# Causal attention: later value sums and exchanged PSUM banks

### Which function is being tuned?

```python
# layer 0 feed-forward is itself an attention block and a mixture of experts;
# the attention that the change touches (b = 32 sequences, t = 256, 16 heads of 8):
def mla_attention(x, Wq, Wdkv, Wuk, Wuv, Wo, ln_g, ln_b):
...
    scores = jnp.einsum('bhqd,bhkd->bhqk', q, k) / np.sqrt(HEAD_DIM)
    causal = jnp.tril(jnp.ones((t, t), dtype=bool))
    scores = jnp.where(causal, scores, -jnp.inf)
    attn = jax.nn.softmax(scores, axis=-1)
    out = jnp.einsum('bhqk,bhkd->bhqd', attn, v).transpose(0, 2, 1, 3).reshape(b, t, D_MODEL)
    return out @ Wo.T
```

### Which lines change?

For the causal stage the second pass writes pairs 0 to 3 to banks 0, 1, 1, 0 of `exp_ring` (before: 0, 0, 1, 1), and the sums of the two pair groups go to rings 1 and 0 (before: 0 and 1). TensorE now issues a unit's pairs 0 and 1 before the sums of pairs 2 and 3 of the unit before, and pairs 2 and 3 before the sums of pairs 0 and 1. The waits are set to match: sums may only write a ring when the exponential that reads it is done. ScalarE's order follows. The plain stages keep their order, but for the first `turn_max`.

```diff
--- before.py
+++ after.py
@@ -689,6 +689,9 @@
 
             return k % 2 == 1 and past(j * RING + k - 2)
 
+        EXP_AT = (0, 1, 1, 0) if causal else (0, 0, 1, 1)
+        SUM_AT = (1, 0) if causal else (0, 1)
+
         def max_place(k, p):
 
             return (0, 1, 1, 0)[p] if k % 2 == 0 else (1, 0, 1, 0)[p]
@@ -789,10 +792,51 @@
                 u = j * RING + k
                 pe.wait_ge(msplit, u + 1)
                 for t in range(TT):
-                    i = nc.tensor.matmul(exp_ring[1][0:4 * UP, 1, t * P:(t + 1) * P],
+                    i = nc.tensor.matmul(exp_ring[SUM_AT[1]][0:4 * UP, 1, t * P:(t + 1) * P],
                                          msp[:, k % 2, t, :, :, :].rearrange("p x r q -> p (x r q)"),
                                          m.ident16[:, :], start=True, stop=True, tile_position=(0, 0))
                 i.then_inc(mturned, 1)
+
+            def place_for_scores2(j, k, p):
+
+                u = j * RING + k
+                n = u * UP + p
+                if causal:
+                    if p == 0 and past(u):
+                        pe.wait_ge(exp_done, u * UP)
+                    if p == 1 and past(u):
+                        pe.wait_ge(u_out, u * 2 - 1)
+                        if has_output(j, k):
+                            pe.wait_ge(ot_out, j * BATCHES + (k - 1) // 2)
+                    if p == 2:
+                        pe.wait_ge(exp_done, n)
+                    if p == 3:
+                        if past(u):
+                            pe.wait_ge(u_out, u * 2)
+                        if has_unit(j, k, 1):
+                            pe.wait_ge(mrow_ready, u + 2)
+                else:
+                    if p == 0 and past(u):
+                        pe.wait_ge(u_out, u * 2 - 1)
+                        if has_output(j, k):
+                            pe.wait_ge(ot_out, j * BATCHES + (k - 1) // 2)
+                    if p == 2:
+                        if past(u):
+                            pe.wait_ge(u_out, u * 2)
+                        if has_unit(j, k, 1):
+                            pe.wait_ge(mrow_ready, u + 2)
+                    if p % 2:
+                        pe.wait_ge(exp_done, n)
+
+            def place_for_values(j, k, qd):
+
+                u = j * RING + k
+                if causal and qd == 0:
+                    pe.wait_ge(exp_done, u * UP + 3)
+                elif causal and (not isinstance(j, int) or u + 1 < UNITS):
+                    pe.wait_ge(exp_done, u * UP + UP + 1)
+                elif causal:
+                    pe.wait_ge(exp_done, UNITS * UP)
 
             def scores2(j, k, p):
 
@@ -800,20 +844,8 @@
                 n = u * UP + p
                 if p == 0:
                     pe.wait_ge(mrow_in[k], (j + 1) * (MROW_DMAS * 16))
-                    if past(u):
-                        pe.wait_ge(u_out, u * 2 - 1)
-                    if has_output(j, k):
-                        pe.wait_ge(ot_out, j * BATCHES + (k - 1) // 2)
-                elif p == 1:
-                    pe.wait_ge(exp_done, n)
-                elif p == 2:
-                    if past(u):
-                        pe.wait_ge(u_out, u * 2)
-                    if has_unit(j, k, 1):
-                        pe.wait_ge(mrow_ready, u + 2)
-                else:
-                    pe.wait_ge(exp_done, n)
-                place = exp_ring[(0, 0, 1, 1)[p]]
+                place_for_scores2(j, k, p)
+                place = exp_ring[EXP_AT[p]]
                 for kt in range(TT):
                     for x in range(2):
                         q0 = P if causal and kt else 0
@@ -827,7 +859,8 @@
 
                 u = j * RING + k
                 pe.wait_ge(masked if causal else exp_done, u * UP + 2 * qd + 2)
-                place = exp_ring[qd][:, 0, 0:T]
+                place_for_values(j, k, qd)
+                place = exp_ring[SUM_AT[qd]][:, 0, 0:T]
                 for kt in range(TT):
                     q0 = P if causal and kt else 0
                     for g in range(QUAD):
@@ -857,8 +890,9 @@
                 pe.wait_ge(t_read, j * BATCHES + k // 2)
                 if not has_unit(j, k, 0):
                     pe.wait_ge(exp_done, UNITS * UP)
+                    pe.wait_ge(u_out, UNITS * 2 - 1)
                 for t in range(TT):
-                    i = nc.tensor.transpose(exp_ring[0][:, 1, t * P:(t + 1) * P], o[:, t, :], m.ident[:, :])
+                    i = nc.tensor.transpose(exp_ring[SUM_AT[0]][:, 1, t * P:(t + 1) * P], o[:, t, :], m.ident[:, :])
                 i.then_inc(ot_ready, 1)
 
             def output(j, k):
@@ -879,7 +913,8 @@
                 for p in range(UP):
                     place_for_scores1(0, k - 2, p)
                     scores1(0, k, p)
-            turn_max(0, 0)
+                    if (k, p) == (1, 1):
+                        turn_max(0, 0)
             pe.wait_ge(w_in, 16)
 
             def step(j, k):
@@ -897,27 +932,31 @@
                 next_scores(0)
                 if here:
                     scores2(j, k, 0)
+                    if causal:
+                        scores2(j, k, 1)
                 if behind:
                     values(jj, kk, 1)
                 if has_unit(j, k, 1):
                     if not behind:
                         pe.wait_ge(mrow_ready, 1)
+                        if causal:
+                            pe.wait_ge(exp_done, 1)
                     turn_max(j + (k + 1) // RING, (k + 1) % RING)
                 next_scores(1)
                 if here:
-                    scores2(j, k, 1)
+                    scores2(j, k, 2 if causal else 1)
                 if has_normalize(j, k):
                     turn_values(j, k)
                 if not even:
                     next_scores(2)
                 if here:
-                    scores2(j, k, 2)
+                    scores2(j, k, 3 if causal else 2)
                 next_scores(2 if even else 3)
                 if here:
                     values(j, k, 0)
                 if has_normalize(j, k):
                     turn_heads(j, k)
-                if here:
+                if here and not causal:
                     scores2(j, k, 3)
                 if even:
                     next_scores(3)
@@ -1035,7 +1074,7 @@
                 if past(u - 1):
 
                     act.wait_ge(mrow_in[(k - 2) % RING], (j + 1 - (k < 2)) * (MROW_DMAS * 16))
-                nc.scalar.activation(mrow[:, k % 2, :], exp_ring[1][0:4 * UP, 1, 0:T], ACT.Copy)\
+                nc.scalar.activation(mrow[:, k % 2, :], exp_ring[SUM_AT[1]][0:4 * UP, 1, 0:T], ACT.Copy)\
                     .then_inc(mrow_ready, 1)
 
             def exps(j, k, p):
@@ -1043,7 +1082,7 @@
                 act.wait_ge(st_ready, n + 1)
                 if p % 2 == 0 and past(n - UP + 1):
                     act.wait_ge(pv_done, (j * RING + k) * 2 + p // 2 - 1)
-                nc.scalar.activation(prob[:, p, :, 0:SW], exp_ring[(0, 0, 1, 1)[p]][:, :, 0:SW], ACT.Exp, scale=SCALE)\
+                nc.scalar.activation(prob[:, p, :, 0:SW], exp_ring[EXP_AT[p]][:, :, 0:SW], ACT.Exp, scale=SCALE)\
                     .then_inc(exp_done, 1)
 
             def keep_values(j, k, qd):
@@ -1051,7 +1090,7 @@
                 act.wait_ge(pv_done, u * 2 + qd + 1)
                 if k % 2 == 0 and qd == 0 and past(u):
                     act.wait_ge(t_ready, j * BATCHES + k // 2)
-                nc.scalar.activation(usb[:, 2 * (k % 2) + qd, :], exp_ring[qd][:, 0, 0:T], ACT.Copy).then_inc(u_out, 1)
+                nc.scalar.activation(usb[:, 2 * (k % 2) + qd, :], exp_ring[SUM_AT[qd]][:, 0, 0:T], ACT.Copy).then_inc(u_out, 1)
 
             def keep_heads(j, k):
 
@@ -1059,7 +1098,7 @@
                 act.wait_ge(ot_ready, b + 1)
                 if past(b):
                     act.wait_ge(proj_ready, b)
-                nc.scalar.activation(oT[:, :], exp_ring[0][:, 1, 0:T], ACT.Copy).then_inc(ot_out, 1)
+                nc.scalar.activation(oT[:, :], exp_ring[SUM_AT[0]][:, 1, 0:T], ACT.Copy).then_inc(ot_out, 1)
 
             rows(0, 0)
 
@@ -1069,17 +1108,23 @@
                 here = has_unit(j, k, 0)
                 if here:
                     exps(j, k, 0)
+                    if causal:
+                        exps(j, k, 1)
                 if past(s) and has_unit(j, k, -1):
                     keep_values(jj, kk, 1)
                 if has_unit(j, k, 1):
                     rows(j + (k + 1) // RING, (k + 1) % RING)
-                if here:
+                if here and causal:
+                    exps(j, k, 2)
+                    exps(j, k, 3)
+                elif here:
                     exps(j, k, 1)
                     exps(j, k, 2)
+                if here:
                     keep_values(j, k, 0)
                 if has_normalize(j, k):
                     keep_heads(j, k)
-                if here:
+                if here and not causal:
                     exps(j, k, 3)
             steps(act, step)
 

```

### What did one profiled run look like?

How to read it: one execution, slowest core, us unless ns; L and a number is a source line. 1 busy time by engine, 2 the same in 40 slices (tenths; PEclk the granted TensorE clock), 3 DMA queues, 4 the chain that set the end, 5 groups by cost and what they waited for, 6 DMA issues and landing times. The chain is left out here.

```text
span 2422.3 us, 58271 instructions
## 1 busy us (share of the span) xinstructions
PE 1782.1 (74%) x18220; PEld 1159.1 (48%) x18220; DVE 1604.6 (66%) x3058; ACT 1334.2 (55%) x2447; POOL 792.8 (33%) x1492
## 2 busy tenths in 40 slices
PE   3749989985589688888855099366499998852897
PEld 2424444444467455555534088233244444441786
DVE  6549899987856477777744023599699999753232
ACT  3538888883323366666631044277488888820343
POOL 5510000002423355555536544233100000036354
PEclk9569999998955699999965599777699999955899
DMA  6853333322434322222202367366522222132442
GB/s 186 265 174 113 104 114 101 112 82 79 136 99 142 116 78 75 73 76 72 70 17 77 121 220 238 96 200 198 151 84 81 79 79 79 49 118 77 135 118 56
DMA packets 350458, 274.96 MB, mean 114 GB/s; under 512 B 86707, under 2 KB 299599, under 8 KB 350336
## 3 DMA queue, kind: packets, MB, share of 16 engines
q1 hardware_dynamic: 339008, 248.40, 34.3%
q0 software_dynamic: 11328, 25.04, 3.0%
HBM read 142.03 MB, written 132.47 MB: 113 GB/s over the span
## 5 line engine op out<-in xcount | busy, mean ns | idle before, releaser
L937 DVE TENSOR_REDUCE plain_neg<-plain_max 128x4 f32<-128x1024 f32 x512 | 607.2, 1219 | 87.6 <-PE plain_max L763 85.2
L1046 ACT ACTIVATE plain_prob<-plain_exp 128x1024 f32<-128x1024 f32 x512 | 509.9, 1022 | 49.4 <-PE plain_exp L823 43.1
L937 DVE TENSOR_REDUCE causal_neg<-causal_max 128x6 f32<-128x768 f32 x256 | 238.4, 953 | 85.8 <-PE causal_max L770 84.5
L835 PE MATMUL plain_exp<-plain_prob,plain_vst 128*9 128x256 f32 x4096 | 270.8, 382 | 31.2 <-ACT plain_prob L1046 31.0
L1007 POOL TENSOR_TENSOR plain_msp<-plain_neg,plain_nil 128x16 bf16<-128x16 f32 x128 | 28.2, 220 | 707.5 <-DVE plain_neg L937 707.5
L763 PE MATMUL plain_max<-kept_kst,kept_qst 48*128 48x256 bf16 x2048 | 192.9, 278 | 88.5 <-DVE plain_neg L937 50.5
L1046 ACT ACTIVATE causal_prob<-causal_exp 128x768 f32<-128x768 f32 x256 | 203.6, 810 | 37.1 <-PE causal_exp L823 32.3
L823 PE MATMUL plain_exp<-kept_qst,kept_kst 50*128 50x256 bf16 x2048 | 200.1, 273 | 3.7 <-DMA kept_qst<-plain_mrow 2.4
L1016 POOL TENSOR_SCALAR_AFFINE_SELECT causal_prob<-causal_prob 128x512 f32<-128x512 f32 x256 | 162.4, 634 | 0.0
L835 PE MATMUL causal_exp<-causal_prob,causal_vst 128*9 128x256 f32 (+1 forms) x2048 | 109.2, 331 | 65.7 <-POOL causal_prob L1016 61.6
L835 PEld LDWEIGHTS plain_exp<-plain_prob,plain_vst 128*9 128x9 f32 x4096 | 87.1, 90 | 145.2 <-ACT plain_prob L1046 64.8
(11 more groups left out here) (306 smaller groups left out, 3936.5 us busy)
## 6 DMA issues: line engine op xcount, KB each, us to landing
kept_qst<-qk_stacks SPq DMA_DIRECT2D x384, 96.0 KB, 2.4
kept_kst<-qk_stacks SPq DMA_DIRECT2D x384, 96.0 KB, 2.4
e_wx<-w_experts SPq DMA_DIRECT2D x35, 514.5 KB, 3.8
slots<-plain_empty SPq DMA_DIRECT2D x16, 645.0 KB, 3.3
e_tok<-slots SPq DMA_DIRECT2D x40, 258.0 KB, 2.9
plain_vst<-v_rows SPq DMA_DIRECT2D x128, 72.0 KB, 2.4
e_tok<-places SPq DMA_DIRECT2D x35, 258.0 KB, 2.9
qk_stacks<-plain_parts SPq DMA_DIRECT2D x64, 128.0 KB
```

What stands on the lines that cost most here:

```text
L835: i = nc.tensor.matmul(place[32 * g:32 * g + VW, q0:T], vst[:, k, kt, h, :], prob[:, h // 2, h % 2, T * kt:T * kt + T - q0], start=kt == 0 ...
L937: nc.vector.tensor_reduce(neg[:, k % 2, :, :, p].rearrange("p t x -> p x t"), scores, AX.X, ALU.max, negate=True).then_inc(s_read, 1)
L1046: nc.scalar.activation(prob[:, p, :, 0:SW], exp_ring[(0, 0, 1, 1)[p]][:, :, 0:SW], ACT.Exp, scale=SCALE)\
```

### What were the times without the change?

| | |
|---|---|
| time, median of 3 runs | 2427.78 us (2424.1 to 2428.68) |
| profiled execution | 2425.17 us, span 2422.3 us |
| TensorE matmul busy | 1782.1 us (74%) |
| VectorE busy | 1604.6 us (66%) |
| ScalarE busy | 1334.2 us (55%) |
| GpSimd busy | 792.8 us (33%) |
| causal exponentials, first to last start | 825.3 to 1232.9 us |

### What was predicted before the run?

No engine was taken as full: VectorE waits for scores while TensorE's in-order queue waits for GpSimd's masks. Saving 0.8 us a pair times 31 pairs, 25 us, a little off for issue gaps, gave 2,405 us, between 2,388 and 2,425.

### Faster or slower?

The kernel now needs 0.98% less time.

The changed kernel takes 2402.34 us (median of 3 runs, 2401.3 to 2405.16) against 2427.78 us before. The ratio is 0.9902, 95% interval 0.9883 to 0.9922: 25.4 us less (the quotient of the two medians is 0.9895, inside that interval). The profiled execution has a span of 2400.5 us, 21.8 less than before.

A forecast was written before the change was run, and what follows sets the result against it.

The forecast's parts named there:

- Odd units shorten, even ones do not: Causal stage: an even unit stays about 6.1 us as before, an odd one takes 5.8 instead of 6.6 us.
- the saving of a pair: Causal stage: 0.8 us less for each pair of units, times 31 pairs 25 us.
- the deduction for issue gaps: A little taken off the 25 us saved in the causal stage, for issue gaps; no size given.
- The sums of a unit's first two pairs bring the gain: TensorE's queue: their 0.36 us wait goes; in odd units sums, projection and next scores move up until VectorE's maxima set the pace.
- The carried sums gain nothing: Sums from the unit before wait for the new unit's first exponential, starting at 1.56 us; before, 1.2 even, 1.6 odd.
- VectorE idles for the next first-pass scores: Causal stage: while TensorE's sums wait for GpSimd's masks, 61.6 us over the stage, next first-pass scores are not issued.
- The slower end it named: First exponential 0.5 us later than thought (row maxima late by DMA) costs 0.4 us in each of 64 units: 2,450 us; slower 0.12.

### Why was the prediction right, and where it was not?

The change made the kernel 25.4 us faster (2427.78 to 2402.34 us, ratio 0.9902, 0.9883 to 0.9922). The main cause: in every odd unit TensorE, which takes its work in order, reaches its output projection and the next unit's scores 0.66 us sooner (the odd unit takes 5.93 us, 6.59 before; the even one 6.23, 6.16 before). Two things no longer stand in front of them: a wait of 0.36 us for GpSimd's mask, ahead of the value sums of the unit's own first two pairs, and the unit's fourth scores, 0.27 us, which are now issued earlier, while TensorE has to wait in any case.

Runs bear this out from three sides. With the masks left out, the kernel before took 54.0 us less (2429.58 to 2375.59 us), and the changed one gained nothing (2404.56 us, ratio 0.9900 against the 0.9902 of the change): the masks were on the path and are off it. With only the fourth scores put ahead of the first pairs' sums, on the old banks, the kernel took 20.2 us less than before. With the fourth scores put back behind these sums in the changed kernel, 8.3 us of the gain were left.

Most of the wait at the sums was not removed but exchanged. Of the 61.6 us before, about 12 stood ahead of the first pairs' sums (0.36 us in each odd unit) and about 50 ahead of the carried ones, those of the last two pairs of the unit before (0.95 us in odd units, 0.55 in even ones). The 12 us are gone. The carried sums now share a bank with the first exponential of the new unit and wait 52.2 us for it, and they start no earlier than they did. This is why only half of the 54 us arrives: without masks in either, the old order is 29.0 us faster than the new one, and scores issued into the new wait brought 17 us.

In the changed kernel the first-pass scores behind the carried sums start 2.52 us after the unit's first scores (1050.40 to 1052.92). Issued ahead of these sums instead, they started 0.7 us after it in an even unit and 1.2 us in an odd one: they could have run, and TensorE's order held them behind the waiting sums. The Trainium skill, "PSUM — Partial Sum Buffer", section "Engine vs sequencer instructions", states that matmuls start and complete in program order; the trace agrees.

**Odd units shorten, even ones do not.** Right. The prediction had 6.1 us for the even and 5.8 us for the odd unit; both came out 0.13 us longer. The saving was thus mis-sized: 0.6 us in this pair (12.76 to 12.16 us) where 0.8 was said. Over the whole stage it is 22.4 us in 32 pairs, 0.7 us each. The predicted 2,405 us was 3 us off. That closeness is in part luck: the saving of a pair was set too high, the deduction for issue gaps was a guess, and the medians differ by 25.4 us where the two profiled spans differ by 21.8.

**The sums of a unit's first two pairs bring the gain.** Right for the changed kernel: the wait of 0.36 us went, and the sums, the projection and the next scores moved up in odd units, as was said. The runs support it less purely than their numbers look (17 to 20 of the 25 us by the one moved group). On the old banks the same move also ended the wait of the carried sums, which then started 0.60 us after the unit's first scores (1.6 in odd and 1.2 in even units before), and 0.23 of the 0.39 us that its odd unit saved lie there. And where the move was taken back out of the change, the sums waited for no mask; ScalarE idled 1.62 us for the fourth scores, which then stood behind these sums and a group of first-pass scores. So the place of the fourth scores counts besides the masks.

**The carried sums gain nothing.** Right in the net, and for the reason given: they start 1.65 us after the unit's first scores, where 1.56 was predicted and 1.6 and 1.2 us were measured before. What the prediction missed is that this nothing is the difference of two large terms. It gave no price to the place of the second score group ahead of these sums. With the sums put ahead of that group again, and the rest of the change kept, the kernel took 2447.57 us, 45 us more than the changed kernel and 20 more than the one before; ScalarE then idled 1.20 us for each second group. The run with the fourth scores alone moved, on the old banks, is 40 us faster than that one. The two differ by the exchange of banks, ScalarE's order and the place of the score groups among the first-pass scores, which together cost these 40 us. The second group's place buys them back with little over: the whole change is 5 us better than the fourth scores moved alone (25.4 against 20.2 us, with intervals that overlap), or 8.3 us better than the kernel before where the first pairs' lag is missing.

**VectorE idles for the next first-pass scores.** Right that it waits for TensorE, wrong in the row. Its wait for scores did not fall but rose, from 64.8 to 70.7 us; its wait for the output projection, which it adds at the end of each odd unit, fell from 26.7 to 5.0 us. The prediction did say that the projection moves up, but took the scores for the thing that counts.

**The slower end it named.** The wait for the first exponential does come in every unit, 0.82 us of standing, and it is dear: with one group of first-pass scores issued ahead of the carried sums, into that wait, the kernel took 2385.03 us, 17 us better than the change. It did not turn the change into a loss, because the carried sums start only 0.1 us later than foreseen. The row maxima that come by DMA were not late: in the steady part TensorE waited for them 0.2 us in all.

The Trainium skill, "PSUM — Partial Sum Buffer", section "PSUM bank collisions raise a hardware error", asks that semaphores guard PSUM by bank and quadrant rather than by address. No run here shows a collision. In this kernel the sums overwrite columns that the exponential reads, so the wait of 0.82 us would be needed in either case.

What stays open is how the 54 us of the masks split between the first and the carried sums in the kernel before; no run took the masks from one group alone. The exchange of banks was not tried with the old order of everything else. Nor were scores issued into the wait for the masks on the old banks, so it is not shown that the exchange is needed to reach 2385 us.

### What carries over to other kernels?

In an in-order queue, put the product that waits for a long chain (exponential, then mask) behind work that another engine needs at once, and look at what stands behind it: the gain may show in the wait of a later instruction, here the residual add. Before paying for a deeper lag with other buffers, try the lag on the old ones: here one group moved gave 20 of the 25 us. When a buffer exchange brings a new wait at the head of the queue, find independent work whose operands are ready and issue it into that wait: here that gave 17 us more.

### What did the runs show of the hardware that I had not expected?

Two exponentials of 128x768 in a row take 1.51 us by their records, one by itself 0.81 us. Each record still lasts about 0.81 us, but the second begins about 0.1 us before the first has ended, so it adds only 0.70 us. The changed kernel has more of them back to back, and the busy time of ScalarE's 256 causal exponentials is 6.6 us less (203.6 to 197.0 us) while the mean of one stays (810 and 809 ns). VectorE's maxima do the same: three in a row take 2.69 us, one 0.95 us. What part of the gain comes from this no run separates.
